# Feed-forward weights split into high and low parts inside the chunk loop, and GpSimd additions in shorter pieces

### Which function is being tuned?

```python
y = _ssd(X, dA, Bh, Ch, CHUNK)            # state-space scan, 8 chunks of 128 tokens
y = y + D[None, None, :, None] * xh
y = _rmsnorm(y * jax.nn.silu(z), norm_w)
h = res + y @ W_out
res2 = h
h = _rmsnorm(h, ln2_w)
h = jax.nn.silu(h @ w1) * (h @ w3) @ w2   # w1, w3: 256 x 1024, w2: 1024 x 256
return res2 + h
```

### What does the change do?

The high parts of w1, w3 and w2 move to memory that only the attention uses later. So ScalarE can cast them during the chunk loop, one slice per chunk, behind the squares; VectorE takes the low parts there too, one slice behind. The cast of w2 no longer waits for the output projection. VectorE's norm of the second group moves behind the second product of the first group, and the first group's norm ahead of the last two residual tiles. GpSimd takes both of its norms' roots first, then the low part of w2 in 8 pieces of 256 columns; the query weights are summed by 256 columns at a time, not by 1,024.

```diff
@@ -115,10 +115,8 @@
         early = sb("early", 2 * E * KD * I)
         k_lo = view(overlay("k_lo", QB * T, QB * T), 0, QB, T)
 
-        fw13_split = [view(overlay(name, below, 2 * KD * FF), 0, 2 * KD, FF)
-                      for name, below in (("ffn_w_hi", E * IB * D - 2 * KD * FF), ("ffn_w_lo", 0))]
-        fw2_split = [view(overlay(name, below, FB * D), 0, FB, D)
-                     for name, below in (("ffn_w2_hi", 2 * KD * FF + FB * D), ("ffn_w2_lo", 2 * KD * FF))]
+        fw13_lo = view(overlay("ffn_w_lo", 0, 2 * KD * FF), 0, 2 * KD, FF)
+        fw2_lo = view(overlay("ffn_w2_lo", 2 * KD * FF, FB * D), 0, FB, D)
         mid = sb("mid", E * IB * D)
         at = 0
         win_sb = view(early, at, KD, N_IN); at += FAC_AT
@@ -156,6 +154,8 @@
 
 
         q_hi, q_lo = (view(overlay(name, 5120 + i * QB * P, QB * P), 0, QB, P) for i, name in enumerate(("q_hi", "q_lo")))
+        fw13_split = (view(overlay("ffn_w_hi", 2 * GW, 2 * KD * FF), 0, 2 * KD, FF), fw13_lo)
+        fw2_split = (view(overlay("ffn_w2_hi", 2 * GW + 2 * KD * FF, FB * D), 0, FB, D), fw2_lo)
         work = sb("work", 7 * 1024)
         wo_sb = view(work, 6144, QB, D)
         sgate = [view(work, 0, GW), view(work, GW, GW)]
@@ -494,15 +494,19 @@
             pool.wait_ge(s_yv, 1)
             nc.gpsimd.tensor_tensor(rstd2[:, :], veps2[:, :], mhalf[:, :], ALU.pow).then_inc(s_yr, 1)
             rstds(PH_FFN, 0)
+            rstds(PH_FFN, 1)
             pool.wait_ge(s_f2hi, 1)
-            nc.gpsimd.tensor_tensor(fw2_split[1], fw2, fw2_split[0].bitcast(F32), ALU.subtract).then_inc(s_f2lo, 1)
-            rstds(PH_FFN, 1)
+            for f in range(FB):
+                nc.gpsimd.tensor_tensor(fw2_split[1][:, f], fw2[:, f], fw2_split[0][:, f].bitcast(F32),
+                                        ALU.subtract).then_inc(s_f2lo, 1)
             for t in range(TT):
                 pool.wait_ge(s_r2, t + 1)
                 nc.gpsimd.tensor_tensor(x[:, t, :], x[:, t, :], xn[:, t, :], ALU.add).then_inc(s_xr, 1)
             pool.wait_ge(s_wq, 16)
             for r in range(1, QH):
-                ins = nc.gpsimd.tensor_tensor(wq_sb[:, 0], wq_sb[:, 0], wq_sb[:, r], ALU.add)
+                for a in range(4):
+                    c = slice(a * KD * QKV // 4, (a + 1) * KD * QKV // 4)
+                    ins = nc.gpsimd.tensor_tensor(wq_sb[:, 0, c], wq_sb[:, 0, c], wq_sb[:, r, c], ALU.add)
                 if r < QH - 1:
                     link(ins)
             ins.then_inc(s_wqsum, 1)
@@ -657,20 +661,21 @@
                 act.wait_ge(s_front_seg, c + 1)
                 nc.scalar.activation(decays[:, b], ps[:, 2, :], ACT.Exp).then_inc(s_exp, 1)
 
+            w13 = fw13.rearrange("p w k n -> p (w k) n")
+
+            def ffn_w_hi(f):
+                c = slice(f * P, (f + 1) * P)
+                nc.scalar.copy(fw13_split[0][:, :, c], w13[:, :, c]).then_inc(s_fwhi, 1)
+
             chunk(0)
             convolved(1)
+            act.wait_ge(s_ffnw, 32)
+            ffn_w_hi(0)
             for c in range(1, TT):
                 chunk(c)
                 squares(c - 1)
+                ffn_w_hi(c)
             squares(TT - 1)
-
-            act.wait_ge(s_ffnw, 32)
-            act.wait_ge(s_ss, TT)
-            w13 = fw13.rearrange("p w k n -> p (w k) n")
-            for f in range(FB):
-                c = slice(f * P, (f + 1) * P)
-                nc.scalar.copy(fw13_split[0][:, :, c], w13[:, :, c]).then_inc(s_fwhi, 1)
-            act.wait_ge(s_mo, TT)
             nc.scalar.copy(fw2_split[0], fw2).then_inc(s_f2hi, 1)
             feature_major(PH_FFN, 0, C_LN2)
             def act_hi(q):
@@ -972,6 +977,12 @@
                         decays[:, b, h * P:(h + 1) * P], ALU.mult, ALU.mult)
                 last.then_inc(s_mt, 1)
 
+            def ffn_w_lo(f):
+                dve.wait_ge(s_fwhi, f + 1)
+                c = slice(f * P, (f + 1) * P)
+                V.tensor_tensor(fw13_split[1][:, :, c], fw13.rearrange("p w k n -> p (w k) n")[:, :, c],
+                                fw13_split[0][:, :, c].bitcast(F32), ALU.subtract).then_inc(s_fwlo, 1)
+
             masked(0)
             for c in range(TT):
                 b = c % 2
@@ -994,6 +1005,9 @@
                 link(ins)
                 V.tensor_tensor(yg[:, :, c * P:(c + 1) * P], yg[:, :, c * P:(c + 1) * P],
                                 zs[:, :, c * P:(c + 1) * P], ALU.mult).then_inc(s_yg, 1)
+                if c:
+                    ffn_w_lo(c - 1)
+            ffn_w_lo(FB - 1)
             dve.wait_ge(s_ss, TT)
             V.tensor_scalar(veps2[:, :], ps[:, 7, 0:TT], 1.0 / D, EPS, ALU.mult, ALU.add).then_inc(s_yv, 1)
             dve.wait_ge(s_yr, 1)
@@ -1014,12 +1028,6 @@
                     else:
                         last = V.tensor_tensor(hT_lo[:, k, c], ps[:, k, :], hi, ALU.subtract)
                 last.then_inc(s_hTlo, 1)
-
-            def ffn_w_lo(f):
-                dve.wait_ge(s_fwhi, f + 1)
-                c = slice(f * P, (f + 1) * P)
-                V.tensor_tensor(fw13_split[1][:, :, c], fw13.rearrange("p w k n -> p (w k) n")[:, :, c],
-                                fw13_split[0][:, :, c].bitcast(F32), ALU.subtract).then_inc(s_fwlo, 1)
 
             def qkv_w_lo(j):
                 dve.wait_ge(s_pwhi, j + 1)
@@ -1045,8 +1053,8 @@
                         act_lo(q - 1)
                     if f == FB - 1:
                         act_lo(q)
-                    if g == 0 and f + 2 < FB:
-                        ffn_w_lo(f + 2)
+                    if g == 0 and f == 1:
+                        normalise(PH_FFN, xn, 1)
 
             def ffn_residual(tiles):
                 for t in tiles:
@@ -1067,14 +1075,13 @@
                     dve.wait_ge(s_r2, t)
                     V.bn_stats(stats[:, t - 1, :], xn[:, t - 1, :])
             variances(PH_FFN, xn, 0, given=GT - 1)
-            for t in range(GT, TT):
+            for t in range(GT, TT - 2):
                 mixer_residual(t)
             normalise(PH_FFN, xn, 0)
-            for f in range(2):
-                ffn_w_lo(f)
+            for t in range(TT - 2, TT):
+                mixer_residual(t)
             feature_major_lo(PH_FFN, 0)
             variances(PH_FFN, xn, 1)
-            normalise(PH_FFN, xn, 1)
             swiglu(0)
             feature_major_lo(PH_FFN, 1)
             ffn_residual(range(GT))
@@ -1439,7 +1446,7 @@
                         pe.wait_ge(s_x1, t - 1)
                     if t % GT == 0:
                         pe.wait_ge(s_ahi, (g + 1) * FB)
-                        pe.wait_ge(s_f2lo, 1)
+                        pe.wait_ge(s_f2lo, FB)
                     for part, (pw, pa) in enumerate(W_PARTS):
                         if t % GT == 0 and pa:
                             pe.wait_ge(s_alo, (g + 1) * FB)
```

### Where does the old version spend its time?

One profiled execution on the slowest core, in us unless ns is written; L12 is line 12 of the kernel. 1 busy time (PEld: TensorE's weight loads), 2 busy tenths in 40 slices (PEclk: granted clock), 3 DMA queues, 4 the chain that ended last, 5 costly groups with the idle time before them and its releaser, 6 DMA issues. The chain is left out here.

```text
span 582.9 us, 9925 instructions
## 1 busy us (share of the span) xinstructions
PE 512.2 (88%) x3274; PEld 418.7 (72%) x3275; DVE 380.2 (65%) x964; ACT 287.3 (49%) x528; POOL 158.1 (27%) x205
## 2 busy tenths in 40 slices
PE   1996977899999999899989999717999999999994
PEld 1645865687797875666768778617888888998883
DVE  4896577746654736777777878455777666666661
ACT  1476353223502345465466656325666666666651
POOL 3703539402002202333223212110322222222222
PEclk9999999899998996899899999957999999999999
DMA  8997001000001009600000002941122222222211
GB/s 336 394 335 221 2 18 55 1 1 0 1 2 36 1 0 396 269 27 30 28 2 28 20 10 74 403 151 28 30 37 36 36 36 36 36 36 36 27 15 22
DMA packets 25780, 47.46 MB, mean 81 GB/s; under 512 B 2192, under 2 KB 21136, under 8 KB 25360
## 3 DMA queue, kind: packets, MB, share of 16 engines
q1 hardware_dynamic: 21232, 41.35, 19.8%
q0 software_dynamic: 4080, 5.15, 6.0%
q10 hardware_dynamic: 432, 0.49, 0.3%
HBM read 32.01 MB, written 14.98 MB: 81 GB/s over the span
## 5 line engine op out<-in xcount | busy, mean ns | idle before, releaser
L1602 PE MATMUL ps<-split,xsT 128*128 128x352 f32 x552 | 95.5, 330 | 0.8 <-DVE split L1244 0.8
L1602 PEld LDWEIGHTS ps<-split,xsT 128*128 128x128 f32 x552 | 89.5, 192 | 1.0 <-issue 1.0
L1244 DVE TENSOR_TENSOR split<-early,split 128x1408 fp32r<-128x1408 f32 x46 | 72.6, 1617 | 1.9 <-ACT split L783 1.9
L1624 PE MATMUL ps<-mid,work 128*128 (+1 forms) x276 | 67.9, 388 | 0.8 <-ACT work L772 0.8
L783 ACT CAST split<-early 128x1408 fp32r x46 | 62.6, 1365 | 0.8 <-issue 0.8
L1624 PEld LDWEIGHTS ps<-mid,work 128*128 128x128 f32 (+1 forms) x276 | 49.7, 189 | 13.4 <-issue 8.7
L1225 DVE TENSOR_TENSOR work<-work,ps 128x704 f32<-128x704 f32 x23 | 20.4, 886 | 56.4 <-PE ps L1602 56.4
L1114 DVE TENSOR_REDUCE nmax<-ps 128x1 f32<-128x128 f32 (+7 forms) x64 | 45.4, 750 | 7.3 <-PE ps L1508 7.2
L564 POOL TENSOR_TENSOR rstd<-mhalf 128x1 f32<-128x1 f32 x23 | 11.4, 494 | 138.3 <-ACT work L779 138.3
L1519 PE MATMUL ps<-cst,work 128*128 128x128 f32 x216 | 35.6, 293 | 4.8 <-DVE work L1122 2.8
L728 ACT COPY work<-ps 128x128 f32<-128x128 f32 (+7 forms) x32 | 20.6, 642 | 33.9 <-PE ps L1519 33.8
(11 more groups left out here) (250 smaller groups left out, 1118.1 us busy)
## 6 DMA issues: line engine op xcount, KB each, us to landing
early<-m_w SPq DMA_DIRECT2D x16, 704.0 KB, 10.1
expert_in<-pad SPq DMA_DIRECT2D x8, 1040.0 KB, 12.6
mid<-m_w SPq DMA_DIRECT2D x8, 640.0 KB, 8.5
work<-expert_in SPq DMA_DIRECT2D x23, 130.0 KB, 2.6
early<-factors SPq DMA_DIRECT2D x1, 2048.0 KB, 12.1
early<-wq SPq DMA_DIRECT2D x1, 2048.0 KB, 16.5
mid<-f_w SPq DMA_DIRECT2D x1, 2048.0 KB, 21.3
rows<-x_in SPq DMA_DIRECT2D x2, 512.0 KB, 4.9
```

Of the source, the lines that this page charges most:

```text
L1244: V.tensor_tensor(lo, (ew1, ew3)[w][:, bass.ds(e, 1), :], hi.bitcast(F32), ALU.subtract).then_inc(s_wlo[w], 1)
L1602: last = mm(ps[:, 2 * w + a, 0:IH], xsT[px][b][:, k, :], split_w[w][pw][:, k, a * IH:(a + 1) * IH], start=(k == 0 and px == pw), stop=(k = ...
L1624: last = mm(ps[:, 6, 0:D], eaT[0:w, b, c, :], we[0:w, c, :], start=(c == 0), stop=(c == IB - 1))
```

### How fast was the old version?

| stretch, us | what runs | PE | DVE | ACT | POOL | PE clock |
|---|---|---|---|---|---|---|
| 50 to 78 | chunk loop | 25.97 | 15.56 | 10.84 | 12.45 | 1.00 |
| 78 to 92 | output projection, norm, first matmuls | 11.05 | 11.52 | 8.36 | 7.80 | 1.00 |
| 92 to 112 | feed-forward, first group | 14.08 | 15.42 | 4.82 | 15.93 | 0.91 |
| 112 to 140 | its end, then the second group | 25.92 | 14.80 | 6.92 | 4.01 | 1.00 |

### What did the forecast say?

The VectorE-ScalarE ring was taken to bound the chunk loop, VectorE's late products to stop TensorE in the feed-forward half. 3.7 - 7.4 - 0.5 = -4.4 us, from 589.4 to 585.0 us, range 581 to 590.

### Faster or slower?

The edit saved 1.1% of the run time.

The changed kernel takes 581.29 us, median of 14 runs (578.31 to 583.61), against 587.92 us for the kernel before, median of 14 runs beside them (584.38 to 590.88). The ratio is 0.9893 with a 95% interval of 0.987 to 0.9916: about 1.1% faster, 6.6 us by the medians. The profiled execution took 581.32 us, with a span of 579.5 us. Against the trace of before, whose execution took 584.7 us, that is only 3.4 us.

The account below looks back on a forecast made before the run.

Parts of the forecast that it names:

- The ring in the loop: Chunk loop, VectorE and ScalarE waiting on each other, 3.40 us a chunk: cast adds 0.53 us, 3.7 us lost; subtraction free.
- The casts behind the loop and the first norm: Behind the chunk loop: removing casts hidden under the output projection gains nothing; the reordered norm gives at most half a microsecond.
- The first group: First half of the feed-forward block: TensorE's stops of 3.13 and 2.78 us and slow stretch nearly all go, 7.4 us won.
- Short pieces: Feed-forward half: GpSimd's work in short pieces helps VectorE need about 1.4 us per block against TensorE's 2.8; no own size.
- the term for the slow stretch: Behind TensorE's second feed-forward stop, two matmuls took 1.19 us instead of 0.71; the stretch costs about 1.5 us more.
- the base it was taken from: Whole kernel: the time before the change, 589.4 us, from which the sum of -4.4 us was taken.
- "within 1%": Whole kernel: changed time within 1% of before, chance 0.60; faster by over 1% 0.30, slower by over 1% 0.10.

### Why the kernel became faster, and by more than forecast

**The main cause.** TensorE no longer stands still in the feed-forward block's first group. Before, VectorE made the second group's norm ahead of the first product that TensorE waited for, and six weight subtractions between the products; TensorE stopped for 3.13 and 2.78 us and ran at half its clock for a while behind the second stop. That group took 30.8 us in two traces of the kernel before and 34.2 us in a third; it takes 23.2 us with the change. Against that stand 3.8 us more in the chunk loop. The medians differ by 6.6 us, 587.92 against 581.29.

**The ring in the loop: right.** The prediction said that the cast lies in a closed ring, in which VectorE and ScalarE wait for each other once per chunk; that it costs 0.53 us a chunk and 3.7 us in all; and that VectorE's new subtraction costs nothing. A chunk went from 3.40 to 3.92 us, the loop from 32.65 to 36.48 us. With the cast put where ScalarE waits anyway, a chunk took 3.40 us, the subtraction included.

**The casts behind the loop and the first norm: right at like clock.** At most half a microsecond was forecast. At full clock the stage from the projection to the transposes fell from 8.47 to 8.02 us (the latter in a run of the change with long GpSimd pieces). In the changed kernel's own trace the clock fell inside the projection, and the stage took 9.72 us; before, it took 10.16 us where the clock fell there.

**The first group: right against the trace that was read, and only for all parts together.** 7.4 us were forecast, 7.56 us measured. The prediction didn't say which part carried it, and none does alone. With the new order and the short pieces alone, the first stop went and one of 2.27 us stayed: 0.9961 of the time before. With only the weights' split moved into the loop the time did not change (1.002, interval 0.9991 to 1.0048), because w2's early cast let GpSimd's subtraction run beside the first group's norm, which then took 4.91 instead of 1.13 us and held TensorE up for 5.10 us, not 1.32. In the whole change GpSimd takes both norms' roots first, which moves that subtraction behind the norm: TensorE waited 0.88 us there. No run put the roots alone in front, so their share against that of VectorE's new order is not shown.

**Short pieces: a small part of it.** They were counted among what keeps VectorE free. The norm beside pieces of 256 columns still took 3.07 us, 1.13 us being its time undisturbed; with long pieces in the same order the first group took 1.1 us more. The Trainium skill, page "SBUF — State Buffer", section "Who interferes with whom", says that the two engines share one pair of ports, that a whole instruction holds it, and that a VectorE instruction with at most one SBUF input outside the two-port modes is not disturbed. The traces agree: the product, with one input in PSUM, took 0.67 to 0.69 us in every trace, beside GpSimd or not, while the activation's subtraction, with both inputs in SBUF, took 0.68 us at best, 2.12 us beside the undivided w2 subtraction and up to 2.56 us beside the additions of 1,024 columns. The norm has one input in SBUF and was slowed all the same; by that rule it would have to run in a two-port mode, which no run here shows.

**The step that failed: the term for the slow stretch, and the base it was taken from.** The prediction put 1.5 us on the matmuls at the lower level and took its sum from 589.4 us, though the trace it was read from was of an execution of 584.7 us. (Its terms add up to 4.2 us, not to the 4.4 us that it states.) The kernel before has executions at a mean clock of 0.954 to 0.957 (584.8 to 585.6 us) and others at 0.943 to 0.946 (589.5 us and more). In a traced one of the second kind, 590.8 us, the first group alone was 3.4 us longer: 1.2 us by longer stops, 2.2 us by matmuls at the lower level of 1.2 GHz behind both stops (1.19 us for two, 0.71 us otherwise). Measured against the changed kernel's blocks, the slow stretches of that group took 1.7 us in the trace that the term was read from, and 4.0 us in this one.

The changed kernel's trace has no such stops; its runs show a mean clock of 0.951 to 0.965. At the same clock, 0.957, the two kernels are 584.8 and 581.5 us: 3.3 us of the 6.6 is saved at like clock, and the other half goes with the clock, whose median rose from 0.948 to 0.958, at 3.5 to 3.7 us per 0.01. With the new order and the short pieces alone, the like-clock time was 582.3 us already, but the median clock stayed at 0.9485: by these lines moving the split adds 0.8 us at like clock and shows mostly in the clock. So 0.75% was forecast and "within 1%" held likeliest, and 1.07% came. Taken from the traced execution, the same forecast would have been 580.3 us, 1.0 us from the 581.3 measured and not 3.7; but trace against trace 3.4 us were won, not 4.4, mainly because the clock fell in the projection there. The base itself, of three runs, was 1.5 us above the median of the fourteen.

**What stays open.** How much of the clock's half comes from the stops that are gone, and how much from elsewhere, is not settled. The loop can be part of it, being less sensitive: a slow stretch in the loop cost the kernel before 1.65 us (34.30 against 32.65), but the changed one nothing (36.48 with it, 36.49 without), since there the ring, not TensorE, sets the pace. Nor did any run show what makes the clock fall in the projection: in five traces of eight its matmuls took 8.84 us, in three 7.15 us, with the ring's longer waits in the loop and without them.

### What carries over to other kernels?

When filler work is moved into a loop, look for the ring of engines that sets the period and put it into an engine's wait, not between two links: the same cast cost 0.52 us a chunk behind the squares and nothing ahead of them. An earlier result also starts its consumer earlier; check what that consumer collides with, since here it took back all that the move had won until the order of the norms, on VectorE and GpSimd, was changed too. And where run times lie in two bands, note which band the trace is from before a sum from it is taken off the median; a stop of TensorE costs its own length and, in some executions, a slow stretch behind it.

### What did the runs show of the hardware?

The same stop is not followed by the same clock. Behind a wait of 3.3 us at the start of the chunk loop, TensorE went on at the full level in two traces of the kernel before, as here, and at half of it in the third (1.22 us for the same two matmuls):

```profile
49.96 0.70 PE L1356 MATMUL ps<-mid,cst 128*128 128x256 f32 x2 [3.32 <-POOL mid L479]
```

The Trainium skill, page "TensorE: Matmul & The Clock Gate", section "HAM oscillation — how this bites in real kernels", puts such drops down to idle gaps between bursts of matmuls. The stops in the first group agree with it in part: behind 2.78 us in the kernel before two matmuls took 1.19 us, but behind 3.13 us in the same trace 0.71 us. The drop in the projection does not: the longest wait that the trace of the changed kernel shows between the first chunks and the projection is 0.97 us, and still the projection took 8.84 instead of 7.15 us. With long pieces on GpSimd it took 7.15 us behind the same waits (the last row):

```profile
78.89 0.61 PE L1391 MATMUL ps<-cst,mid 128*128 128x1 f32 x4 [0.28 <-ACT mid L652]
80.47 0.61 PE L1391 MATMUL ps<-cst,mid 128*128 128x1 f32 x4 [0.97 <-ACT mid L652]
...
81.33 0.61 PE L1387 MATMUL ps<-cst,mid 128*128 128x1 f32 x4 [0.97 <-ACT mid L648]
```
